# Graph attention: the weighted sum of V with V as the stationary operand, 32 columns at a time

### What does this kernel compute?

```python
Q = (x @ Wq.T + bq).reshape(-1, 8, 32)      # K and V alike
scores = einsum('ehd,egd->ehg', Q[src], K[tgt]) / sqrt(32)
attn = softmax(scores, axis=-1)
msg = einsum('ehg,egd->ehd', attn, V[tgt]).reshape(-1, 256) + edge_emb[edge_types]
out_e = msg @ Wo.T + bo
messages = segment_sum(out_e, src, num_segments=6250)
```

### What was edited?

The two operands of the values product change places. V is now stationary, 32 columns (one head g) at a time, and `em` of one g and one tile j streams as 64 columns (8 units, 8 heads h). The result of tile j goes to PSUM partitions 32j to 32j+31, the column group j of the array, and the eight g add up there. That makes 32 products a quad (64 instructions) in place of 16 (32 instructions); all of the result is of use, and it stands already turned. So `turn` on TensorE, `sums_out` on VectorE, their buffers and the `fold` matrix go; ScalarE copies each half batch (512 columns) from PSUM straight to `ys`, as it did from the turned bank.

```diff
-                def turned_out(batch, half):
-                    act.wait_ge(s_y, batch * 16 + half * 8 + 8)
+                def sums_out(batch, half):
+                    act.wait_ge(s_pv, batch * 16 + half * 8 + 8)
                     ge(act, s_w, batch)
-                    nc.scalar.activation(ys[:, 512 * half:512 * half + 512], PS[4], ACT.Copy).then_inc(s_ye, 1)
+                    nc.scalar.activation(ys[:, 512 * half:512 * half + 512], PS[2 + half], ACT.Copy).then_inc(s_ye, 1)
...
-                        if k == 3 and not first:
-                            turned_out(i - 1, 1)
-                        if k == 11:
-                            turned_out(i, 0)
                         expand(q, k % 2)
+                        if k == 1 and not first:
+                            sums_out(i - 1, 1)
+                        if k == 10:
+                            sums_out(i, 0)
...
-                def sums_out(pr, par):
-                    dve.wait_ge(s_pv, pr * 2 + 2)
-                    ge(dve, s_y, pr * 2 - 2)
-                    for c in range(2):
-                        rows = slice(64 * c, 64 * c + 64)
-                        last = nc.vector.tensor_copy(xs[par][rows, :].rearrange("p (t d) -> p t d", d=D),
-                                                     PS[2 + par][rows, :].rearrange("p (t d) -> p t d", d=64)[:, :, 32 * c:32 * c + 32])
-                    last.then_inc(s_xe, 1)
...
-                def values(q, pr, slot, k):
+                def values(q, half, slot, k):
                     par = k % 2
-                    bank = 2 + (k // 2) % 2
+                    bank = PS[2 + k // 8]
                     pe.wait_ge(s_em, q + 1)
-                    if k % 2 == 0:
-                        ge(pe, s_xe, pr - 1)
-                    for j in range(4):
-                        o = PS[bank][:, 256 * par + 64 * j:256 * par + 64 * j + 64]
-                        for gp in range(4):
-                            last = nc.tensor.matmul(o, em[par][:, j, 2 * gp:2 * gp + 2].rearrange("p g u h -> p (g u h)"),
-                                                    ring[slot][:, j, HD + 64 * gp:HD + 64 * gp + 64], start=gp == 0, stop=gp == 3)
+                    if k % 8 == 0:
+                        ge(pe, s_ye, half - 1)
+                    for g in range(H):
+                        for j in range(4):
+                            last = nc.tensor.matmul(bank[32 * j:32 * j + 32, 64 * (k % 8):64 * (k % 8) + 64],
+                                                    ring[slot][:, j, HD + D * g:HD + D * g + D], em[par][:, j, g].rearrange("p u h -> p (u h)"),
+                                                    start=g == 0, stop=g == H - 1)
                     last.then_inc(s_pv, 1)
-
-                def turn(pr, hf, k):
-
-                    pe.wait_ge(s_xe, pr + 1)
-                    if k % 8 == 0:
-                        ge(pe, s_ye, hf)
-                    for q in (k, k + 1):
-                        nc.tensor.matmul(PS[4][:, 64 * (q % 8):64 * (q % 8) + 64], xs[(k // 2) % 2][:, P * (q % 2):P * (q % 2) + P], fold,
-                                         start=True, stop=True).then_inc(s_y, 1)
```

More of the change, by code:

```diff
@@ L814, in gnn_kernel @@
         at += 4096
-        xs = [carve(at + 256 * i, 256) for i in range(2)]
-        ys = carve(at + 512, 1024)
-        at += 1536
+        ys = carve(at, 1024)
+        at += 1024
         wobd = carve(at, H * 512).rearrange("p (h c) -> p h c", h=H)
@@ L835, in gnn_kernel @@
         ebobd = spare(8784, 512)[0:12]
-        fold = spare(9296, 64)
         um = spare(9360, 8)
@@ L858, in gnn_kernel @@
         s_pv = sem("s_values_summed")
-        s_xe = sem("s_sums_out")
-        s_y = sem("s_sums_turned")
-        s_ye = sem("s_turned_out")
+        s_ye = sem("s_sums_out")
         s_ct4 = sem("s_types_counted")
@@ L900, in _ @@
                                                 pattern=[[-SL, 8]], channel_multiplier=1))
-                ks.link(nc.gpsimd.affine_select(out=um, in_=um, compare_op=ALU.is_ge, fill=0.0, base=SL - 1,
-                                                pattern=[[SL, 8]], channel_multiplier=-1))
-                ks.do(nc.gpsimd.tensor_tensor(fold, ident[:, 0:64], ident[:, 64:P], ALU.add))
+                ks.do(nc.gpsimd.affine_select(out=um, in_=um, compare_op=ALU.is_ge, fill=0.0, base=SL - 1,
+                                              pattern=[[SL, 8]], channel_multiplier=-1))
                 def queries(par, column):
@@ L991, in body @@
                             counts_out(i)
-                act.wait_ge(s_k4, 4)
+                act.wait_ge(s_k4, 3)
                 act.wait_ge(s_k4v, 6)
@@ L1001, in _ @@
                 body(NBT - 1, last=True)
-                turned_out(NBT - 1, 1)
+                sums_out(NBT - 1, 1)
                 projected_out(NBT - 1)
@@ L1085, in body @@
                             keys(q + 4, (k + 4) % RING, k % 2, i * 2 + (k + 4) // RING + 1)
-                        if k % 2 == 1 and not (first and k == 1):
-                            sums_out(i * 8 + (k - 3) // 2, ((k - 3) // 2) % 2)
                         if k % 4 == 1 and not (last and k >= 9):
@@ L1118, in _ @@
                 body(NBT - 1, last=True)
-                sums_out(NBT * 8 - 1, 1)
                 unit_onehots(NBT - 1)
@@ L1196, in body @@
                         if not (first and k == 0):
-                            values(q - 1, i * 8 + (k - 1) // 2, (k - 1) % RING, (k - 1) % 16)
-                        if k % 2 == 0 and not (first and k < 4):
-                            turn(i * 8 + (k - 4) // 2, i * 2 + (k - 4) // 8, (k - 4) % 16)
+                            values(q - 1, i * 2 + (k - 1) // 8, (k - 1) % RING, (k - 1) % 16)
                         if not first:
@@ L1208, in body @@
                             types(i + 1, 0)
-                pe.wait_ge(s_k4, 4)
+                pe.wait_ge(s_k4, 3)
                 pe.wait_ge(s_k4v, 6)
@@ L1219, in _ @@
                 body(NBT - 1, last=True)
-                values(NQ - 1, NQ // 2 - 1, 7, 15)
-                turn(NQ // 2 - 2, NBT * 2 - 1, 12)
-                turn(NQ // 2 - 1, NBT * 2 - 1, 14)
+                values(NQ - 1, NBT * 2 - 1, 7, 15)
                 for part in range(5):
```

### Where does the old version spend its time?

How to read it: one execution, slowest core, us unless ns; L and a number is a source line. 1 busy time by engine, 2 the same in 40 slices (tenths; PEclk the granted TensorE clock), 3 DMA queues, 4 the chain that set the end, 5 groups by cost and what they waited for, 6 DMA issues and landing times. The chain is left out here.

```text
span 11501.7 us, 179710 instructions
## 1 busy us (share of the span) xinstructions
PE 8311.1 (72%) x51250; PEld 7697.3 (67%) x51250; DVE 5835.1 (51%) x15079; ACT 4361.7 (38%) x11701; POOL 7281.7 (63%) x7455
## 2 busy tenths in 40 slices
PE   6799999998899999999999994444444434444442
PEld 3599999998899999999998884333333323333331
DVE  7744444444666666666666665333333333333333
ACT  1266556555666666666666662000000000000001
POOL 0177777776656656666565551777777747777773
PEclk7555555555999999999999996555555555555555
DMA  2222222222655555555557993222222212222222
GB/s 86 74 92 91 88 90 93 88 88 72 184 162 165 165 162 166 163 164 164 163 167 154 155 155 82 52 52 53 52 53 53 52 52 52 52 52 52 52 52 70
DMA packets 501501, 1160.84 MB, mean 101 GB/s; under 512 B 180373, under 2 KB 255879, under 8 KB 474761
## 3 DMA queue, kind: packets, MB, share of 16 engines
q0 software_dynamic: 356992, 870.57, 30.0%
q1 hardware_dynamic: 142188, 280.07, 6.7%
q10 hardware_dynamic: 1949, 4.33, 0.1%
HBM read 1114.61 MB, written 46.26 MB: 101 GB/s over the span
## 5 line engine op out<-in xcount | busy, mean ns | idle before, releaser
L1432 POOL DMA_INDIRECT arena<-h_tab,sortbuf x3232 | 3072.8, 951 | 1332.8 <-issue 977.5
L1513 PE MATMUL psum<-arena 128*128 128x128 f32 x6464 | 1670.3, 441 | 2421.9 <-DMA arena<-h_tab,sortbuf 1722.7
L1513 PEld LDWEIGHTS psum<-arena 128*128 128x128 f32 x6464 | 1437.8, 328 | 2654.5 <-issue 2653.3
L947 ACT ACTIVATE arena<-arena,sortbuf 128x256 f32<-128x256 f32 x4864 | 2006.5, 495 | 1118.6 <-PE psum L1149 1117.0
L638 POOL DMA_INDIRECT recs<-arena x1616 | 1748.2, 1082 | 1034.9 <-DVE arena L749 566.8
L1481 DVE TENSOR_SCALAR arena<-iota,arena,keepbuf 128x128 f32<-128x128 f32 x3232 | 1099.5, 363 | 1681.8 <-PE psum L1513 1285.9
L1442 ACT ACTIVATE sortbuf<-keepbuf 128x8 int32 x404 | 84.3, 209 | 3970.3 <-PE psum L1513 3949.1
L927 POOL DMA_INDIRECT sortbuf<-kv_tab,sortbuf x1216 | 1149.8, 946 | 592.1 <-issue 373.9
L1136 PE MATMUL psum<-arena 128*128 128x128 f32 x9728 | 1329.6, 295 | 139.3 <-issue 87.8
L1136 PEld LDWEIGHTS psum<-arena 128*128 128x128 f32 x9728 | 1256.5, 208 | 227.6 <-issue 153.8
L927 POOL DMA_INDIRECT keepbuf<-kv_tab,sortbuf x912 | 873.7, 958 | 442.6 <-issue 275.6
(11 more groups left out here) (260 smaller groups left out, 10641.5 us busy)
## 6 DMA issues: line engine op xcount, KB each, us to landing
arena<-node_row SPq DMA_DIRECT2D x101, 1024.0 KB, 4.7
arena<-r_row SPq DMA_DIRECT2D x101, 1024.0 KB
arena<-h_tab,sortbuf POOLq DMA_INDIRECT x3232, 2.5
recs<-arena POOLq DMA_INDIRECT x1616
sortbuf<-kv_tab,sortbuf POOLq DMA_INDIRECT x1216, 3.7
keepbuf<-kv_tab,sortbuf POOLq DMA_INDIRECT x912, 3.7
kv_tab<-arena SPq DMA_DIRECT2D x49, 256.0 KB, 2.0
q_tab<-arena SPq DMA_DIRECT2D x49, 128.0 KB, 1.9
```

Of the source, the lines that this page charges most:

```text
L947: last = nc.scalar.activation(em[par][:, :, :, u, :], w4, ACT.Copy, scale=um[:, u:u + 1])
L1432: nc.gpsimd.indirect_dma_start(rows_in[t], None, h_tab[layer], bass.IndirectOffsetOnAxis(ap=idx[u][:, t % GE:t % GE + 1], axis=0)).then_in ...
L1513: nc.tensor.matmul(PS[t // GE][:, 0:P], ohw[t % 4], rows_in[t], start=t % GE == 0, stop=t % GE == GE - 1).then_inc(s_mm, 1)
```

### How fast was the old version?

| | |
|---|---|
| median of three runs | 11490.95 us (11487.7 to 11511.38) |
| the profiled execution, own time | 11503.46 us |
| its span in the trace | 11501.7 us |
| PE (TensorE products) busy | 8311.1 us (72%) |
| POOL (GpSimd) busy | 7281.7 us (63%) |
| DVE (VectorE) busy | 5835.1 us (51%) |
| ACT (ScalarE) busy | 4361.7 us (38%) |
| line 1149 (values): products, instructions | 19,456 |
| line 1136 (scores): products, instructions | 9,728 |

### What happened to the run time?

The edit saved 5.4% of the run time.

The kernel after took 10872.24 us (median of four runs, 10868.58 to 10873.36), the kernel before, beside it, 11489.33 us: a ratio of 0.9457 with a 95% interval of 0.9446 to 0.9468. That is 617 us less. The profiled execution spans 10866.8 us, against 11501.7 us.

What follows compares the result with a forecast made beforehand. TensorE at 6.67 - 3.69 (old values) - 0.3 (turns) + 2.5 (new values) = 5.2 us a quad and GpSimd at 5.3, with waits 5.55; 1.12 x 608 = 680 us saved, so 10,810 us, range 10,580 to 11,300.

Steps and rivals of the forecast that it cites:

- TensorE sets the pace before: Attention stage, kernel before: TensorE's products busy 977 of 1000 us, 150 quads of 6.67 us each; other engines 60 to 68%.
- The new products cost 40 ns an instruction: Values product on TensorE: 64 smaller instructions at an estimated 40 ns, 2.5 us a quad, if column groups run side by side.
- GpSimd is next: Attention stage: four and a quarter gathers a quad, each 0.945 us plus 0.31 us of issue, make 5.3 us.
- Waits between two close engines: Attention stage: TensorE at 5.2 and GpSimd at 5.3 us, with waits between them, give 5.55 us a quad.
- The saving holds for 608 quads: Whole attention stage: 1.12 us saved on each of 608 quads, 680 us in all.
- The total: Whole kernel: 680 us saved, 10,810 us, range 10,580 to 11,300; faster 0.78, same 0.05, slower 0.17.
- The rival: products and loads that do not overlap: Values product on TensorE: serial loads, 90 ns an instruction, 5.8 us a quad, about 12,580 us; chance about one in seven.
- A granted clock that falls as the array fills less: TensorE in the attention stage: a falling clock would add to the serial case; no size or separate chance given.

### Why was the prediction right in its time, and where its steps were not?

The forecast was 10,810 us, 680 us saved; 10,872 us were measured, 617 us saved. A quad below is four tiles of 128 edge slots, and there are 608 of them. Each tile's products write 32 PSUM partitions of their own, and these go with one column group, 32 columns, of TensorE's array.

The main cause is that the change takes TensorE off the path of the attention stage. Summing the weighted V rows fell from 3.69 to 1.10 us a quad, most of it because small products in four column groups run side by side, and the pace of a quad fell from 6.67 us (TensorE) to 5.32 us (GpSimd's issue of gathers). With the same products ordered one column group after the other, they took 3.18 us a quad and the kernel 11187.87 us, beside a kernel before of 11473 us.

- *TensorE sets the pace before, at 6.67 us a quad.* Right: it was busy 977 of 1000 us.
- *The new products cost 40 ns an instruction, 2.5 us a quad, going by the 35 ns of the small products that count edge types.* This was mis-sized: 17 ns, 1.10 us. All the type counts lie in one column group, so their 35 ns was no price for products that rotate over four. The error put TensorE at 5.2 us, next to GpSimd's 5.3, and so brought in the allowance for waits below.
- *GpSimd is next, at 5.3 us a quad.* Right, and it is the step that carries the time: 5.32 us, with a gather every 1.25 us and next to no wait for another engine. With the queries taken off it, leaving 4 gathers a quad in place of 4.25, a quad took 5.05 us.
- *Waits between two close engines make it 5.55 us.* Too much by 0.23 us: TensorE was not close, at 778 of 1000 us, and GpSimd kept its interval.
- *The saving holds for 608 quads.* This step failed. 113.5 quads hold only padding, whose gathers all read one row of the table; there a packet takes 0.32 us in place of 0.18, and a quad about 7 us in both kernels. The filled quads gave 494.5 x 1.35 us = 668 us. Of that 617 us arrived: 7.3 us a padding quad after, against 7.0 before, is some 30 us of the difference, and the remainder was not traced. With the padding spread over 128 rows the kernel after took 197 us less and the kernel before 36 us less, and the change was worth 784 us.
- *The total.* That it came so near was partly luck. At 5.32 us for all 608 quads the saving would have been 821 us; the cautious 5.55 us took 140 us off the forecast, and the padding took 204 us off the result.
- *The rival: products and loads that do not overlap, 90 ns an instruction and a slower kernel.* It did not come. Even one column group after the other, an instruction took 50 ns, and 3.02 us of loads lie within the same 3.18 us as the products. The Trainium skill, in "TensorE: Matmul & The Clock Gate", Part 3, has a line that a load overlaps products in flight only where the row groups differ. This trace does not agree with that line: all loads here cover all 128 rows, and since 64 streamed columns alone are some 64 ns (an estimate from products of 512 columns, 515 ns each), 50 ns leave no room for a load in series. The report of the Trainium skill, in the same part, that products in column tiles run side by side agrees with this trace, with 17 ns against 50.
- *A granted clock that falls as the array fills less.* It did fall, from 0.96 to 0.89 on average, with stretches near half in which summing the V rows took 1.90 us. But with the same 32-column products one column group after the other, and TensorE busy 962 of 1000 us, it was 0.98, so it was not the narrow products as such that brought it down. It did not set the pace, since GpSimd's gathers stayed 1.25 us apart.

### What carries over to other kernels?

When the engine that sets the pace is relieved, price the next one by its interval from issue to issue, not by its busy share: GpSimd looked 60% busy in the kernel before, and its 637 gathers in 1000 us, at 1.25 us each, were 80% of the time. A saving per iteration counts only in the iterations where the relieved engine was the limit; look at the windows of the whole stage, the end too, and ask what the padding does there. Small products should rotate over the column groups: their order alone was worth 2.1 us a quad of TensorE's time here, and 341 us of the kernel's.

### What did the runs show of the hardware?

- Products of 64 columns in four column groups, in rotation, go at 17 ns an instruction at a granted clock of 1.00; one group after the other, 50 ns at 0.98. With 128 stationary columns in place of 32, the same 64 streamed columns took 115 ns.
- Gathers whose 128 rows are all the same row of the table cost the DMA engines 0.32 us a packet, against 0.18 for different rows, and at a share of 0.9 move only 150 GB/s. Spread over 128 zero rows they cost no more than the others: the kernel was 197 us faster for it. With 18.5% of the rows on that one row, in the filled quads, no cost showed. Why one row is slow was not tried.
- An indirect gather of 128 rows takes GpSimd 0.95 us, and the next one starts 1.25 us after its start, which makes 800 in 1000 us; the kernel after issued 798.
